# Two blocks' expert weights ahead of the rows, and a new order of products, evictions and small steps in the projection loop

**Trace summary.** The page is one execution under the profiler, slowest core; times in us unless marked ns, Lnnn a source line. Parts: engine busy times, 40 slices in busy tenths (PEclk is TensorE's granted clock), DMA queues, the critical chain, the costliest instruction groups (busy, mean ns, idle before and its releaser), DMA issues.

```text
span 2587.2 us, 36298 instructions
## 1 busy us (share of the span) xinstructions
PE 2432.6 (94%) x13912; PEld 1474.6 (57%) x13912; DVE 920.6 (36%) x2014; ACT 1498.9 (58%) x2160; POOL 416.1 (16%) x442
## 2 busy tenths in 40 slices
PE   7997699997978879999999999999999999999999
PEld 5786588874556642222222222222236888888888
DVE  4777222226658862111210121021133333334332
ACT  2331122213446679999999999999994332332331
POOL 1245200007334421001000100010010000000000
PEclk9998799998989989999999999999999999999999
DMA  9922666643112353111411221011003000000000
GB/s 386 392 86 96 226 234 230 233 152 95 38 44 107 109 139 94 46 45 38 108 46 42 66 80 30 18 45 57 7 5 151 25 25 8 18 25 25 25 9 9
DMA packets 110848, 233.79 MB, mean 90 GB/s; under 512 B 17332, under 2 KB 55988, under 8 KB 107844
## 3 DMA queue, kind: packets, MB, share of 16 engines
q1 hardware_dynamic: 102228, 179.03, 21.5%
q10 hardware_dynamic: 2304, 35.65, 3.2%
q0 software_dynamic: 6144, 16.79, 2.0%
HBM read 133.89 MB, written 97.58 MB: 89 GB/s over the span
## 4 chain that ended last, share of the span: by engine, by line
PE 35%; ACT 25%; issue 7%; DVE 4%; POOL 2%; DVEq 0%; ACTq 0%; POOLq 0%
ACT pq_prob L1883 24%; PE pq_ps L1755 6%; PE pq_ps L1738 5%; PE pq_ps L1740 5%; PE pq_ps L1739 5%; PE pq_ps L1653 4%; PE pq_ps L1635 3%; PE pq_ps L1511 1%; POOL pq_prob L1487 1%; PE pq_ps L1557 1%; PE pq_ps L1713 1%; PE pq_ps L1764 1%; DVE pq_headsq L2011 0%; PE pq_ps L1580 0%; DVE pq_xh L1997 0%
## 5 line engine op out<-in xcount | busy, mean ns | idle before, releaser
L1883 ACT ACTIVATE pq_prob<-pq_ps 128x1024 f32<-128x1024 f32 (+3 forms) x1152 | 987.0, 1116 | 31.4 <-PE pq_ps L1635 25.5
L1653 PE MATMUL pq_ps<-pq_prob,s_vx 128*17 128x512 f32 (+3 forms) x4608 | 568.9, 566 | 11.6 <-POOL pq_prob L1487 9.5
L1635 PEld LDWEIGHTS pq_ps<-pq_qst,pq_kst 50*128 50x128 f32 x2304 | 207.8, 184 | 568.3 <-ACT pq_prob L1883 523.7
L1635 PE MATMUL pq_ps<-pq_qst,pq_kst 50*128 50x512 f32 (+3 forms) x2304 | 491.6, 466 | 17.0 <-ACT pq_prob L1883 13.2
L1487 POOL TENSOR_SCALAR_AFFINE_SELECT pq_prob<-pq_prob 128x512 f32<-128x512 f32 x128 | 86.6, 677 | 888.8 <-ACT pq_prob L1883 888.8
L2049 DVE RECIPROCAL pq_out_n<-pq_den 128x512 f32<-128x512 f32 x32 | 107.3, 3353 | 267.4 <-DMA pq_den<-den 267.3
L2043 DVE COPY pq_o_sb<-pq_ps 128x512 f32<-128x512 f32 x32 | 22.0, 687 | 506.5 <-PE pq_ps L1653 506.2
L1653 PEld LDWEIGHTS pq_ps<-pq_prob,s_vx 128*17 128x17 f32 x4608 | 76.5, 95 | 158.7 <-issue 127.2
L688 ACT ACTIVATE l_ex_hid<-l_ps,l_ex_w 128x256 f32<-128x256 f32 x78 | 32.8, 471 | 211.4 <-PE l_ps L561 211.4
L1915 ACT ACTIVATE f_ha<-pq_ps 128x512 f32<-128x512 f32 x96 | 57.4, 598 | 158.1 <-PE pq_ps L1740 157.9
L561 PE MATMUL l_ps<-l_ex_xT,l_ex_w 128*128 128x256 f32 x624 | 141.8, 380 | 0.3 <-ACT l_ex_xT L682 0.3
(11 more groups left out here) (327 smaller groups left out, 3611.6 us busy)
## 6 DMA issues: line engine op xcount, KB each, us to landing
xs<-l_zeros ACTq DMA_DIRECT2D x16, 2176.0 KB, 21.0
l_ex_w<-w2s SPq DMA_DIRECT2D x39, 640.0 KB, 5.7
l_ex_w<-in_w SPq DMA_DIRECT2D x39, 514.0 KB, 3.7
l_ex_xt<-xs SPq DMA_DIRECT2D x39, 256.0 KB, 2.7
xs<-l_ex_y SPq DMA_DIRECT2D x39, 256.0 KB, 2.2
kT<-pq_turned SPq DMA_DIRECT2D x8, 1024.0 KB, 4.2
qT<-pq_turned SPq DMA_DIRECT2D x8, 1024.0 KB, 4.2
pq_kst<-kT SPq DMA_DIRECT2D x64, 128.0 KB, 2.9
```

The costliest lines, as they stand in the source:

```text
L1635: last = nc.tensor.matmul(ps[:, 2 * pair_of[m] + a, q0:], kst[g % 2][64 * a:64 * a + 50, pair, kc * CH + j * P:kc * CH + (j + 1) * P], qst ...
L1653: last = nc.tensor.matmul(ps[32 * h:32 * h + VW, 6 + u % 2, q0:], vx[:, kc, j, (g * GH + h) * VW:(g * GH + h + 1) * VW], prob[:, n % RING, ...
L1883: nc.scalar.activation(prob[:, n % RING, 2 * pair:2 * pair + 2, q0:], ps[:, 2 * pair_of[m]:2 * pair_of[m] + 2, q0:], ACT.Exp).then_inc(exp ...
```

**Timings so far.**

| | before |
|---|---|
| median of three runs | 2589.29 us |
| profiled execution, its time | 2588.89 us |
| its span in the trace | 2587.2 us |
| TensorE matmul busy | 2432.6 us (94%) |
| ScalarE busy | 1498.9 us (58%) |
| VectorE busy | 920.6 us (36%) |
| GpSimd busy | 416.1 us (16%) |
| expert weights, per block | 514.0 KB and 640.0 KB, 39 blocks |

**Computes.**

```python
h = _layernorm(x) * (1 + cb) + sb                 # layer 0, experts
for e in range(8):
    y += we[..., e:e+1] * (relu(h @ W1[e] + b1[e]) @ W2[e] + b2[e])
x = x + gb * y
h = _layernorm(x) * (1 + ca) + sa                 # layer 1, linear attention: qf, kf, v
x = x + ga * ((q_kv / denom) @ wo.T + bo)         # "out" product, per chunk
h = _layernorm(x) * (1 + cb) + sb                 # input of the softmax-attention block
hn = _rms(h, n1_w)
q, k, v = _rms(hn @ wq.T, qn_w), _rms(hn @ wk.T, kn_w), hn @ wv.T    # per head
```

**Modification.** The edits: the weights of two blocks rather than five are issued ahead of the rows, those of blocks 2 to 4 behind their own block's rows. In the gather of chunk 1, one tile rather than two is issued ahead of chunk 0's inverse deviation on GpSimd, and the first chunk's statistics are taken tile by tile. In the projection loop the output product of `new` stands ahead of the first two query-key products of `mid`; ScalarE evicts it (`oT`) ahead of `hT`, and writes the high half of the keys ahead of the raw query-key rows; VectorE adds the output's first half ahead of the low half of the keys; GpSimd takes the RMS factor of `new` in the step itself, ahead of the head norm of `mid`.

```diff
@@ -228,7 +228,7 @@
         ps_x = [bank[i][:].rearrange("p (k n) -> p k n", k=KH) for i in (0, 1)]
         ps_u = [bank[i][:].rearrange("p (j n) -> p j n", j=2) for i in (5, 6, 7, 4)]
         ps_d = [bank[i][:].rearrange("p (t n) -> p t n", t=BT) for i in (2, 3)]
-        table_set = sem("table_set")
+        table_set, lk_tile_added = sem("table_set"), sem("lk_tile_added")
         ex_turned, ex_xT_ready, ex_up_done, ex_hid_act, ex_hid_dve, ex_down_done, ex_y_ready = (sem("ex_" + x) for x in
             ("turned", "xT_ready", "up_done", "hid_act", "hid_dve", "down_done", "y_ready"))
         ex_w1_loaded, ex_w2_loaded, ex_x_loaded = ([sem(f"ex_{n}{i}") for i in range(WR)] for n in ("w1_loaded", "w2_loaded", "x_loaded"))
@@ -284,7 +284,7 @@
                 sp.wait_ge(x1_ready, 2 * NC)
                 sp.wait_ge(state_ready, TILES * NC)
                 sp.wait_ge(table_set, 1)
-                for n in range(WR):
+                for n in range(2):
                     e = sp.value_load(s["table"][0:1, 0, n:n + 1], min_val=0, max_val=E0 - 1)
                     sp.dma_start(ex_w1[:, n], w1_d[e]).then_inc(ex_w1_loaded[n], 16)
                     sp.dma_start(ex_w2[:, n], w2_d[e]).then_inc(ex_w2_loaded[n], 16)
@@ -311,7 +311,7 @@
                             sp.wait_ge(ex_hid_dve, 2 * m + 2)
                             sp.wait_ge(ex_down_done, m + 1)
                         sp.dma_start(ex_xt[:, i], xs[at]).then_inc(ex_x_loaded[i], 16)
-                        if m >= 0:
+                        if n >= 2:
                             sp.dma_start(ex_w1[:, i], w1_d[e]).then_inc(ex_w1_loaded[i], 16)
                             sp.dma_start(ex_w2[:, i], w2_d[e]).then_inc(ex_w2_loaded[i], 16)
 
@@ -376,9 +376,9 @@
                 for i in range(2):
                     g.wait_ge(ex_y_stored[i], 16 * ((BLOCKS + 1 - i) // 2))
                 gather(0)
-                gather(1, (0, 1))
+                gather(1, (0,))
                 keys_rstd_of(0)
-                gather(1, (2, 3))
+                gather(1, (1, 2, 3))
                 for step in range(lk_STEPS):
                     if live(step + 2):
                         gather(step + 2)
@@ -958,6 +958,9 @@
                             v.wait_ge(lk_half_added, t + 1)
                             last = nc.vector.scalar_tensor_tensor(X[:, 0, t, :], lk_yg[:, 0, t, 1, :], s["cw"][:, 0, t, 1:2], X[:, 0, t, :],
                                                                   ALU.mult, ALU.add)
+                            last.then_inc(lk_tile_added, 1)
+                            v.wait_ge(lk_tile_added, t + 1)
+                            last = nc.vector.bn_stats(lk_stats[:, t, :], X[:, 0, t, :])
                         last.then_inc(lk_x2_ready, 1)
                     else:
                         v.wait_ge(lk_gathered[c % YR], 16 * 2 * TILES * ((c + YR - 1) // YR if c % YR == 0 else c // YR + 1))
@@ -969,11 +972,11 @@
                             if r == 0:
                                 v.wait_ge(lk_half_added, TILES + c)
                     v.wait_ge(lk_x2_ready, c + 1)
-                    for t in range(TILES):
-                        last = nc.vector.bn_stats(lk_stats[:, t, :], X[:, c, t, :])
-                    last.then_inc(lk_bn_done, 1)
-                    v.wait_ge(lk_bn_done, c + 1)
                     if c:
+                        for t in range(TILES):
+                            last = nc.vector.bn_stats(lk_stats[:, t, :], X[:, c, t, :])
+                        last.then_inc(lk_bn_done, 1)
+                        v.wait_ge(lk_bn_done, c)
                         v.wait_ge(lk_rstd_ready, c)
                     for t in range(TILES):
                         last = nc.vector.bn_aggr(lk_mv[:, t, :], lk_stats[:, t, :])
@@ -1447,11 +1450,6 @@
                 g.wait_ge(const_set, 2)
                 for step in range(NC + 1):
                     new, mid, old = step, step - 1, step - 2
-                    if live(mid):
-                        g.wait_ge(ssq_ready, mid + 1)
-                        nc.gpsimd.tensor_scalar(rms[:], ssq[:], 1.0 / D, RMS_EPS, ALU.mult, ALU.add).then_inc(rms_sum, 1)
-                        g.wait_ge(rms_sum, mid + 1)
-                        nc.gpsimd.tensor_tensor(rms[:], rms[:], halfneg[:], ALU.pow).then_inc(rms_ready, 1)
                     if live(new):
                         nc.gpsimd.tensor_tensor(X[:, new], X[:, new], s["bo1"][:].unsqueeze(1).to_broadcast([P, TILES, D]), ALU.add).then_inc(bo_added, 1)
                     if step == 1:
@@ -1475,6 +1473,11 @@
                         nc.gpsimd.tensor_scalar(rstd[:], mv[:, :, 1], 1e-5, None, ALU.add).then_inc(rstd_sum, 1)
                         g.wait_ge(rstd_sum, new + 1)
                         nc.gpsimd.tensor_tensor(rstd[:], rstd[:], halfneg[:], ALU.pow).then_inc(rstd_ready, 1)
+                    if live(new):
+                        g.wait_ge(ssq_ready, new + 1)
+                        nc.gpsimd.tensor_scalar(rms[:], ssq[:], 1.0 / D, RMS_EPS, ALU.mult, ALU.add).then_inc(rms_sum, 1)
+                        g.wait_ge(rms_sum, new + 1)
+                        nc.gpsimd.tensor_tensor(rms[:], rms[:], halfneg[:], ALU.pow).then_inc(rms_ready, 1)
                     if live(mid):
                         g.wait_ge(headsq_ready, 2 * mid + 2)
                         if mid:
@@ -1541,11 +1544,6 @@
                             for t in range(TILES):
                                 last = nc.tensor.transpose(ps[:, 6 + h, t * P:(t + 1) * P], o_n[:, t, h * P:(h + 1) * P], s["ident"][:])
                             last.then_inc(ot_done, 1)
-                    if live(mid):
-                        pe.wait_ge(hT_act, mid + 1)
-                        pe.wait_ge(hT_dve, mid + 1)
-                        project(mid, 0, 0)
-                        project(mid, 1, 1)
                     if live(new):
                         pe.wait_ge(oT_ready, 2 * new + 2)
                     if live(last_c):
@@ -1558,6 +1556,11 @@
                                                         start=k == 0, stop=k == KH - 1)
                             if t % 2:
                                 last.then_inc(out_done, 1)
+                    if live(mid):
+                        pe.wait_ge(hT_act, mid + 1)
+                        pe.wait_ge(hT_dve, mid + 1)
+                        project(mid, 0, 0)
+                        project(mid, 1, 1)
                     if live(old):
                         pe.wait_ge(khi_ready, old + 1)
                         pe.wait_ge(klo_ready, old + 1)
@@ -1569,10 +1572,10 @@
                                                            halves[:, t, 1, g * GH:(g + 1) * GH].rearrange("p h k n -> p (h k n)"), s["ident"][:])
                             last.then_inc(kt_done, 1)
                     if live(mid):
-                        pe.wait_ge(raw_ready, 4 * mid + 2)
-                        pe.wait_ge(square_done, 4 * mid + 2)
-                        project(mid, 2, 0)
-                        project(mid, 3, 1)
+                        for t in (2, 3):
+                            pe.wait_ge(raw_ready, 4 * mid + t - 1)
+                            pe.wait_ge(square_done, 4 * mid + t - 1)
+                            project(mid, t, t - 2)
                         if live(new):
                             pe.wait_ge(x3_ready, 2 * new + 2)
                         for t in range(TILES):
@@ -1800,25 +1803,20 @@
                     if live(last_c):
                         act.wait_ge(qn_ready, last_c + 1)
                         nc.scalar.activation(top[:], top[:], ACT.Sqrt, scale=float(HD)).then_inc(root_ready, 1)
+                    if live(new):
+                        for h in range(KH):
+                            act.wait_ge(ot_done, 2 * new + h + 1)
+                            nc.scalar.activation(oT[:, h, :], ps[:, 6 + h, :], ACT.Copy).then_inc(oT_ready, 1)
                     if live(mid):
                         act.wait_ge(trans_done, mid * 2 + 1)
                         if mid:
                             act.wait_ge(v_proj, 2 * mid)
                         nc.scalar.activation(hT[:, 0, :], ps[:, 4, :], ACT.Identity, scale=nw[:, 0, 0:1]).then_inc(hT_act, 1)
-                    if live(new):
-                        for h in range(KH):
-                            act.wait_ge(ot_done, 2 * new + h + 1)
-                            nc.scalar.activation(oT[:, h, :], ps[:, 6 + h, :], ACT.Copy).then_inc(oT_ready, 1)
                     if live(last_c):
                         act.wait_ge(down_ready, last_c + 1)
                         if last_c:
                             act.wait_ge(st_done, last_c)
                         nc.scalar.activation(shift[:, :, :, 0].bitcast(F32R), down[:], ACT.Copy, scale=-1.0).then_inc(shi_ready, 1)
-                    if live(mid):
-                        if mid:
-                            act.wait_ge(headsq_ready, 2 * mid)
```

(22 more changed lines are left out.)

**Forecast.** It took TensorE's wait for rows at the experts and the projection loop's chain across engines as the bounds. From 2589.3 us, -7.5 (experts), +0.5 (gather) and +18.5 (loop) gave 2600.8, predicted as 2601 us, range 2588 to 2610.

**Outcome.** The edit cost 1.2% of the run time.

The changed kernel takes 2619.14 us (median of four runs, 2618.67 to 2621.77) against 2589.11 us (2586.66 to 2594.95): a ratio of 1.0117, with a 95% interval of 1.0104 to 1.0129. It is 30.0 us slower. The forecast was 2601 us, in a range of 2588 to 2610.

The account below looks back on a forecast made before the run.

Parts of the forecast that it names:

- the charge for the loop: Projection loop: 3.9 us on each of steps 3 to 7, less 1 us from steps 1 and 2, 18.5 us slower.
- the gain ahead of it: From last row scatter to loop: 7.5 us saved at the expert blocks, 0.5 us lost in the gather.
- the query-key products, 3.5 us, move behind the shift wait: Projection loop, from step 3: TensorE waits for the shift, then does these products behind the output product; values end 3.5 us later.
- the value eviction had no slack: Projection loop: squares, RMS factor and next step's start hang on ScalarE's value eviction, so the 3.5 us delay passes on.
- 3.9 us on each of steps 3 to 7: Projection loop: the later values plus part of the query evictions behind the RMS factor, 19.5 us in all.
- a part of it was hidden slack in VectorE: Projection loop: 1.06 us of query evictions now stand between RMS factor and its use, but only partly cost time.
- the later output product eats it: Projection loop: VectorE's idle for the high keys, 2.01 us a step, is filled, but brings no net gain.
- The expert blocks: First expert blocks: without three blocks' weights, rows are asked for and land sooner; about 7.5 us saved, and it stays saved.
- The strongest way to the other side: Projection loop: VectorE's order alone paces it, winning 2 us on each of six steps, 2570 us; faster by over 0.3%: 0.10.

**Why the prediction was wrong in size.**

The direction was right and the time was not: slower by 12 us was forecast, slower by 30.0 us was measured. In the profiles the projection loop lost 28.5 us where 18.5 were forecast, and the part from the last row scatter to the loop saved 1.2 us where 7.0 were forecast; so the charge for the loop missed 10.0 us and the gain ahead of it 5.8 us, and the rest lies outside both.

**The main cause** is the new order of the projection loop, which went from 224.6 to 253.1 us. With the whole loop put back and the rest of the change kept, the kernel takes 2586.2 us, so the loop costs 33 us by the medians and 28.4 us by the profiles; the difference lies outside the loop, as the part behind it, the same program, took 5.4 us less in that run's profile. In the steady step, 30.75 us against 25.6 us, the output product now waits for VectorE's shift, two query-key products that used to fill this wait run behind it, and the value eviction, the squares, the RMS factor, the head norm, the query evictions and the rows' scaling follow one after another.

**The order on TensorE.** The forecast said that the query-key products, 3.5 us, move behind the shift wait and push the values back by as much. That is what the trace shows: from the shift's transpose to the end of the value eviction it took 13.05 us before and 18.15 us after. But 5.1 us is more than 3.5, and the term that was missing is the granted clock. While the query-key products filled the wait, the output product took 3.62 us; now TensorE stands 2.7 us just before it, and it takes 5.31 us at a mean clock of 0.68. With eight extra products in that wait it took 3.62 us again, though the step stayed at 30.67 us, as they ended 1.8 us behind the shift. With the shift's transpose moved behind the query-key products the loop was 8.8 us shorter (2610.3 us), and the steps in which the output product ran at full speed took 27.4 us, against 25.6 us before the change. With TensorE's order alone put back the kernel takes 2609.9 us, and the loop is 12.3 us shorter: not the 25.5 us that 5.1 us in each of five steps would make.

The forecast also said that the value eviction had no slack. Before the change it had a little: the transposes of the scaled rows ended at 838.05 us, but VectorE, busy with its sums, took them up at 838.82 us.

```profile
836.99 1.06 PE L1536 MATMUL pq_ps<-s_ident,pq_xn 128*128 128x128 f32 x8 [2.56 <-ACT pq_xn L1798]
...
838.82 0.74 DVE L1955 TENSOR_SCALAR pq_hT<-pq_ps,pq_nw 128x512 f32<-128x512 f32 x1
```

**The charge per step.** The step that failed is "3.9 us on each of steps 3 to 7", a sum of single costs with no term for the clock and none for the moves of ScalarE and VectorE: it was 5.15 us a step, and the loop's last step, charged with nothing, brought more: from step 7's output product to the loop's end 46.5 us against 39.3. From step 2's output product to the end the loop lost 32.3 us where 19.5 were forecast. Steps 1 and 2 gave back 3.8 us up to that product, not 1.

**The RMS factor behind which the head norm stands.** The forecast left 0.4 us of each 3.9 to it, since "a part of it was hidden slack in VectorE". With the factor's place alone put back, the kernel takes 2601.6 us, and the loop is 11.1 us shorter. But moved alone in the old loop it lengthens the loop by 0.9 us (by the medians, 2592.6 us against 2586.2 us, it may be more). The chains fit both: in the old loop VectorE's sums set the pace and left the factor's path a little slack, in the changed loop the late squares leave none. No run shows this by itself.

**What the forecast passed over.** It charged nothing for the moves of ScalarE and VectorE, and said only that their gain is lost ("the later output product eats it"). With TensorE's order and the factor both put back (2602.9 us), the loop is still 16.4 us longer than with the whole loop put back. Evicting the transposed rows ahead of the transposed output again shortens it by 6.8 us (2598.6 us). Taking the keys' low half ahead of the output adds instead changes nothing (2602.8 us). The 9.7 us that remain with the rows' eviction put back were not taken apart: the raw rows are still evicted behind the keys' halves, TensorE still waits for them tile by tile, and the keys' low half, which now lies on the chain, was not put back together with the eviction. Nor do the parts add up: TensorE's order gives 12.3 us when put back alone and 0.8 us when the factor is already back. So no one move is the cause by itself; what is shown is that the new order as a whole ties the engines into one chain, and how much of the loss each put-back returns.

**The expert blocks.** The forecast took 7.5 us for them and said that it stays saved. The size was off: it let the rows be asked for 2.6 us after the last scatter's start, and it was 5.2 us, against 7.2 before, so the first transpose came 5.2 us sooner and not 7.5. It did not all stay either: at the first gather 4.1 us were saved, and 2.9 us of that was lost again before the loop. 1.3 us of it is GpSimd's wait for the first chunk's statistics, for which the forecast had 0.5 us; 1.7 us appear between the third and fourth chunk's inverse deviation, and their cause wasn't tried.

**The strongest way to the other side**, that VectorE paces the loop and TensorE has slack, failed on the same point: VectorE's idle time for the high keys did go (2.0 to 2.4 us a step before), and in steps 3 to 7 it waits up to 3.7 us for the output product instead.

**What to carry to other kernels.**

Before a product is moved ahead of others, look at what filled the time up to its own latest input: if the moved work has to wait there, the work that used to hide the wait comes on top. On TensorE the idle time can be paid again in what follows: here 2.7 us of it made the next product take 5.31 us instead of 3.62. In a software-pipelined loop where several engines are each a fraction of a microsecond from being the limit, price a reordering by the whole chain of one step and not by the wait that it fills, and put the moves in one at a time: here single costs of 0.9 and 11 us belong to the same move in two surroundings.

**What was unexpected of the hardware.**

TensorE's granted clock after short waits was not the same from step to step. Before the change, a wait of 2.56 us was followed by full speed (1.00 over the next 3 us), and in the next step a wait of 2.75 us by 0.75 over the following 3.1 us and 0.80 over the 4.6 us behind them, which makes up 1.4 of the 1.7 us between the old loop's steps, 24.8 and 26.4 us in turn. After the change, 3.4 us of idle time were followed by 0.54 over 3.5 us, and 2.7 us of idle time just behind that by 0.68 over 5.3 us, and so in each of steps 3 to 7. Two of the stretches before the change:

```profile
837.00:840.00 3.00, 2.23 (x17) 1.96 (x18) 2.97 (x5) 1.17 (x2) 0.44 (x1) 1.00 0.59 218
...
861.90:865.00 3.10, 2.25 (x14) 2.04 (x15) 3.03 (x6) 0.80 (x3) 0.51 (x1) 0.75 0.62 228
```

Eight float32 products of 256 columns took 3.7 us, as 16 recorded matmuls: the profile counts two for each of these products, and one for each transpose (8 written and 8 recorded).
